# VectorE's order within a state of a selective scan: side work behind the input product and behind the half product

## The diff under test

The input product of the first half of the next state stands directly behind the first scan, ahead of `side(0)`. The half product `outputs` stands directly behind the second scan (and behind the splitting work that some states have), ahead of `side(1)`. The rest of the order is the same, and so are all waits and counts.

```diff
@@ def slot(b, k, n, side), VectorE
                 if after and last:
                     step_input(*after, 0)
-                side(0)
                 if not last:
                     inputs(b, k, n + 1, 0)
+                side(0)
                 scan(b, k, n, 1)
...
                     split_rest(*after)
-                side(1)
                 first, new_rows = is_int(b, 0), rows_at(b, k, n)
...
                 outputs(b, k, n)
+                side(1)
                 scan(b, k, n, 2)
```

## What the kernel has to compute

```python
def step(h, inp):                       # over 1024 positions
    dtt, ut, bt, ct = inp
    dA = jnp.exp(dtt[..., None] * A)
    h = h * dA + (dtt * ut)[..., None] * bt[:, :, None, :]
    y = jnp.einsum('bkdn,bkn->bkd', h, ct)
    return (h, y)
...
x = x + _L0_conv_ref(_gn(x), ...)       # scan, layer norm, gelu
t = _to_tokens(x)
t = t + _L1_attn_ref(_ln_t(t), ...)     # causal attention, 1024 tokens of 384
t = t + _L1_ffn_ref(_ln_t(t), ...)      # 4 experts of 1536, best 2
```

## Where the time went without the edit

| what | value |
| --- | --- |
| median of 3 runs | 4279.69 us (4276.63 to 4279.96) |
| profiled execution | 4277.73 us, span 4275.9 us |
| busy: TensorE, VectorE, GpSimd, ScalarE | 3467.7, 3215.1, 3023.8, 2017.5 us |
| 1860 to 1985 us (attention beside the scan): TensorE, VectorE, ScalarE, GpSimd | 99.28, 117.10, 63.38, 114.95 us of 125 |
| 2020 to 2250 us (experts beside the scan): the same | 213.88, 197.82, 143.16, 204.47 us of 230 |

### One profiled run, no edit

How to read it: one execution, slowest core, us unless ns; L and a number is a source line. 1 busy time by engine, 2 the same in 40 slices (tenths; PEclk the granted TensorE clock), 3 DMA queues, 4 the chain that set the end, 5 groups by cost and what they waited for, 6 DMA issues and landing times.

```text
span 4275.9 us, 26856 instructions
## 1 busy us (share of the span) xinstructions
PE 3467.7 (81%) x9129; PEld 1617.1 (38%) x9240; DVE 3215.1 (75%) x2030; ACT 2017.5 (47%) x2105; POOL 3023.8 (71%) x1422
## 2 busy tenths in 40 slices
PE   5666666477998999487998997688999895899999
PEld 2222222145334334154343342363333332644443
DVE  5999999989888888989888889898888894100000
ACT  2434344354665657455655565455656553211111
POOL 3888788789888889798888898798889893000000
PEclk8777778778999999688999998798999997999999
DMA  2111111111232223112232232112222231012222
GB/s 81 54 44 50 44 44 60 50 35 57 99 102 94 94 97 104 59 40 79 97 108 82 98 114 84 45 62 80 94 99 98 94 106 36 23 52 74 74 76 72
DMA packets 79409, 316.22 MB, mean 74 GB/s; under 512 B 9245, under 2 KB 16285, under 8 KB 79273
## 3 DMA queue, kind: packets, MB, share of 16 engines
q1 hardware_dynamic: 79272, 314.51, 21.8%
HBM read 306.55 MB, written 7.93 MB: 74 GB/s over the span
## 4 chain that ended last, share of the span: by engine, by line
PE 36%; DVE 29%; ACT 16%; issue 10%; POOL 8%; DMA 0%; SPq 0%; DVEq 0%; POOLq 0%; another core or an unknown queue 0%; ACTq 0%
DVE h L1017 17%; PE ps L1521 12%; PE ps L1539 11%; ACT ps L653 6%; DVE dbu L1002 6%; POOL h L512 5%; POOL acc L533 3%; ACT L653 3%; PE ps L1253 3%; ACT hid L792 2%; PE ps L1385 2%; ACT L792 2%; PE ps L1417 2%; PE ps L1438 1%; DVE ps L1154 1%
## 5 line engine op out<-in xcount | busy, mean ns | idle before, releaser
L1017 DVE TENSOR_TENSOR_SCAN h<-ps,dbu 128x1024 f32<-128x1024 f32 x768 | 1756.5, 2287 | 198.2 <-ACT ps L653 151.9
L512 POOL TENSOR_TENSOR h<-h,cbc 128x1024 f32<-128x1024 f32 (+1 forms) x768 | 1522.1, 1987 | 441.9 <-DVE h L1017 440.0
L653 ACT ACTIVATE ps<-dt,ch 128x1024 f32<-128x1024 f32 x768 | 858.7, 1118 | 1427.3 <-DVE h L1017 1425.3
L533 POOL TENSOR_TENSOR acc<-acc,h 128x1024 f32<-128x1024 f32 x602 | 1425.7, 2381 | 103.3 <-DVE h L1029 71.4
L1539 PE MATMUL ps<-hid,ring 128*128 128x512 f32 x2304 | 1090.6, 614 | 5.4 <-issue 2.1
L1521 PE MATMUL ps<-xln,ring 128*128 128x512 f32 x2304 | 1044.8, 597 | 27.3 <-ACT dt L643 17.7
L1002 DVE TENSOR_TENSOR dbu<-dtu,ps 128x1536 f32<-128x1536 f32 (+2 forms) x576 | 898.4, 1560 | 118.8 <-PE ps L1350 107.6
L1539 PEld LDWEIGHTS ps<-hid,ring 128*128 128x128 f32 x2304 | 450.8, 197 | 544.1 <-issue 520.2
L1521 PEld LDWEIGHTS ps<-xln,ring 128*128 128x128 f32 x2304 | 438.9, 192 | 549.5 <-issue 517.1
L792 ACT ACTIVATE hid<-ps,b_sb 128x512 f32<-128x512 f32 x384 | 254.5, 685 | 447.0 <-PE ps L1521 445.2
L1385 PE MATMUL ps<-h,ident 128*128 128x512 f32 x512 | 351.9, 828 | 102.2 <-POOL h L512 102.2
(11 more groups left out here) (135 smaller groups left out, 2132.3 us busy)
## 6 DMA issues: line engine op xcount, KB each, us to landing
ring<-in_wpk SPq DMA_DIRECT2D x192, 768.0 KB, 4.2
cbc<-c_rows SPq DMA_DIRECT2D x256, 512.0 KB, 3.7
spare<-in_x SPq DMA_DIRECT2D x7, 1536.0 KB, 8.3
out<-x SPq DMA_DIRECT2D x4, 1536.0 KB, 7.5
ring<-qk_rows SPq DMA_DIRECT2D x4, 576.0 KB, 5.9
ring<-in_wqkv SPq DMA_DIRECT2D x4, 576.0 KB, 6.9
tmp<-in_gmat SPq DMA_DIRECT2D x4, 448.0 KB, 3.4
u<-in_x SPq DMA_DIRECT2D x1, 1536.0 KB, 8.1
```

The costliest lines, as they stand in the source:

```text
L512: pool.tensor_tensor(h[:, j, first:], h[:, j, first:], cbc[:, n % 2, first:], ALU.mult).then_inc(hc_done, 1)
L533: pool.tensor_tensor(acc[:, j, :], so_far[:, j, :], h[:, j, :], ALU.add).then_inc(acc_done, count)
L653: act.activation(banks(DA, 2), dt[:, k % 2, j, :], ACT.Exp, scale=nega[:, j, n + k * N:n + k * N + 1]).then_inc(da_done, 1)
L1017: dve.tensor_tensor_scan(rev(h[:, j, :], k), rev(banks(DA, 2), k), rev(dbu[:, n % 2, j, :], k), 0.0, ALU.mult, ALU.add).then_inc(scan_done, 1)
```

## Timing with the edit

Slower: a run takes 1.2% more time than it did.

The changed kernel took 4331.59 us (median of 4 runs, 4324.99 to 4332.69), the kernel before 4279.22 us beside it: ratio 1.0121, 95% interval 1.0106 to 1.0136. That is 52 us slower, where a gain of 2 us was forecast. The profiled execution is the fastest of the four (4324.99 us).

A forecast was written before the change was run, and what follows sets the result against it. VectorE was taken as close to full, held back most by ScalarE's Exp (145.5 of 176.0 us that scans wait). Gains of 5 to 8 us against 6 us lost gave about 2 us net: 4277 us, range 4266 to 4290.

The forecast's parts named there:

- moves only those scalings that fall into the first two gaps: Late expert states on VectorE: beyond these scalings the order was said to stay; no time was set for them.
- The sum itself: Three images: gains of 5 to 8 us against some 6 us lost, taken as a net gain of about 2 us.
- That VectorE's busy time stays: VectorE, whole kernel: no arithmetic is added or removed, so its busy time was to stay as before.
- The gains: Images 1 to 3: 0.8 us at the gate scores plus 1 to 2 us of GpSimd's 4.2 us an image.
- The loss in the norms: Centring after the scan: its means come behind the B row on TensorE, so its first product adds about 0.5 us.
- Tile 8: Half product waits for its C row and the 1.22 us maximum falls behind it: 1.2 us lost, half again in another tile.
- the maximum's delay: Tile 8 on VectorE: the maximum waits until 1937.33 + 0.69 instead of starting at 1935.55, for 1.2 us lost.
- The strongest way to the other side: ScalarE's Exp for the third scan slips; 1 us in ten states of three images makes 4308 us; slower, chance 0.16.

## Review

### Why the prediction was wrong

A time near 4277 us, within 0.2% of the kernel before, was forecast; the kernel took 4331.6 us, 1.2% more, an outcome that had been given a chance of 0.16.

**The main cause.** The change cost 52 us, and most of it lies in one state of 64 in each of three images, state 24 counted from 0, where the side work ahead of the second scan is an expert scaling. With the scaling put back ahead of the input product in that state alone, the changed kernel took 4295.2 us instead of 4331.6; with only that swap made in the kernel before, it took 4309.9 us instead of 4279.5. TensorE makes the B row for the product behind 5.3 us of expert matmuls and then waits for the scaling. Before, the scaling filled the time until the row was there. Behind the product it starts 4.8 us later after the scan (2115.16 - 2108.20 against 2088.01 - 2085.80 gives 6.96 against 2.21 us) and TensorE pauses 5.6 us instead of 0.85. Behind that pause its granted clock is 0.50 for at least 8 us in image 2, and the C row for the half product comes so late that VectorE waits 6.8 us instead of 1.4. Of the 10.35 us that the state loses there, 4.8 are the later order and 5.6 the lower clock; in image 1, where the clock was back sooner, the same order cost 5.7 us in all. With the row made ahead of those matmuls, and VectorE's order left as changed, the kernel took 4307.1 us: 24.5 us came back.

**The step that failed** was the first one: that in the expert states the change "moves only those scalings that fall into the first two gaps". They were seen and given no price. One of them has a consumer that waits, as TensorE's next matmul needs the bank that the scaling reads, and the product put ahead of it cannot start for 3.0 us, because its row is not there. The sum priced waits that existed in the trace of before, and this one was 0.85 us there, because the order was what kept it short. A term of about 26 us by the trace, 30 us with only this swap made in the kernel before, stood at nothing.

**The sum itself** did not come out as written. Gains of 5 to 8 us against losses of 6 give between 1 us lost and 2 us gained; the 2 us that were forecast are its upper end. Against 52 us this decided nothing.

**That VectorE's busy time stays** was wrong too: it rose from 3215.1 to 3229.2 us with the same instructions. The half product ahead of the side work sets GpSimd's sum free, and GpSimd then reads SBUF while VectorE runs operations with both inputs in SBUF. With only the half product moved, the two comparisons of the gate (which rank the experts of each token) took 1.97 and 2.32 us instead of 0.91 and 0.30, and 0.29 each when one input came from PSUM; the last part of the residual add went from 0.68 to 2.50 us in both kernels. Together that is 4.9 us an image and 14.7 us in three, which accounts for the 14.1 us; with only the input product moved, all three kept their old times. For the residual add the cause is read from the traces, and no run took one of its inputs out of SBUF. The Trainium skill, "SBUF — State Buffer", section "Who interferes with whom", says that a VectorE instruction with two SBUF inputs contends with a GpSimd instruction that reads SBUF, that the one which comes second is blocked for the whole of the other, and that a tensor_scalar can take the shared ports too. The traces agree: the comparison of 2.32 us ended 0.16 us behind GpSimd's two sums, and once the comparisons were out of the way, the small addition of a constant (a tensor_scalar), 0.17 us before, took 1.81 us and ended with GpSimd's sum. The half product alone made the kernel 13.7 us slower (4292.2 us), and 8 us (4287.4 us) with one input of the comparisons in PSUM.

**The gains came nearly as forecast, and were small.** GpSimd's sum waited 0.7 us instead of 11.6 in one image's early stretch, but scans waited for GpSimd 3.0 us instead of 4.2 there, and 21.8 instead of 25.1 us over three images: 3.3 us where 3 to 6 were set. The wait of 0.83 us ahead of the gate scores vanished in each image.

**The loss in the norms was mis-sized.** 0.5 us an image was set for the centring in state 1. Counted from the image's first scan, the first scan of state 2 starts 2.0 to 2.3 us later, and that of state 6 starts 6.0 to 6.4 us later. The centring is the head of a chain over ScalarE (squares), TensorE (mean), ScalarE (logarithm and Exp) and back to VectorE, which waits for its end in the same state, so that a delay at its head shows in full: the centring began 5.29 us behind the scan's start instead of 3.66, and the wait at the end of the chain was 3.41 us instead of 2.49. The kernels with one move alone divide the rest: state 1 loses 2.4 to 2.7 us with only the input product moved, and state 2 loses 1.65 us with only the half product moved, where the residual add is 1.8 us longer. State 3, a second norm, loses 2.2 to 2.3 us in the changed kernel and 1.0 us with the input product alone; it was not tried by itself.

**Tile 8** lost 1.8 us from its second to its third scan (6.76 against 4.96 us), against 1.2 forecast. The half products of one tile, which stand in the attention states, waited 15.4 us for their C row instead of 2.2 over three images, a wait that the sum had only as the maximum's delay. Yet over all, states 6 to 16 added only 1.5 us in the three images.

**The strongest way to the other side**, slower, was put down to ScalarE, whose Exp would slip. It did not: scans wait for it 145.5 us before and after. The side was right by luck, as the mechanism and its 4308 us were not.

### What to carry to other kernels

Before moving a piece of side work behind something that may wait, ask of each piece who waits for its result, and whether what is put ahead of it can start at once. Work that fills an unavoidable wait is free where it stands; moved behind the wait, it adds both to its consumer's time. A wait that is short in the trace of before may be short because of the very order that is to be changed, and setting another engine free earlier can cost time if it then reads the memory that this engine needs.

### What was not expected of the hardware

- A pause of TensorE can cost more than its length, and not always the same. Behind 5.62 us of pause at least 8 us of work ran at granted clock 0.50 in image 2, and the state cost 10.3 us; in image 1 the clock was back sooner, and it cost 5.7 us. Behind pauses of 2.2 us the clock fell too: in two images four matmuls took 3.55 us and the next four 1.98, in the third 3.20 and 3.78 (the state cost 1.7 and 5.0 us). Even behind 0.85 us both outcomes are there: four matmuls took 3.31 us in the kernel before, and 1.98 us in the kernel with the scaling put back. One kernel's runs spread from 4325 to 4333 us; this may be why.
- A VectorE operation on 8 numbers a partition took 1.81 us instead of 0.17 beside GpSimd's sum, and 128x128 comparisons 2.32 us instead of 0.30. Once the comparisons were out of GpSimd's way, the next operation that needs SBUF in that way took up part of the wait.
